# The convolution kernel's tables from ScalarE's functions to polynomials on GpSimd, with later kernel products, twelve weight slots and the last pair's rows turned by TensorE

## The chip, the cores and the metric

The kernel runs on one core of a Trainium2 chip. The metric is the device time of one execution in microseconds (us). Engines are named as in the profile: PE is TensorE, PEld its weight loads, ACT is ScalarE, DVE is VectorE, POOL is GpSimd, SP is SyncE, which only issues DMAs here.

## The reference

x has shape (128, 64, 1024): 128 samples, 64 channels, 1024 times. Two conditional residual layers are added to it.

```python
# layer 0: a small MLP over channels, weights picked per sample
W = W_sess[session_ids]; b = b_sess[session_ids]            # 8 sessions, 64 x 128
h = gelu(einsum('bct,bch->bht', x * cmask, W) + b)          # exact gelu
x = x + (einsum('bht,hs->bst', h, W2) + b2) * tmask
# layer 1: a causal convolution per channel with a kernel made of 64 damped modes
dt = exp(log_dt); A = -exp(log_A_real) + 1j * A_imag
Ct = C * (exp(A * dt) - 1) / A
K = 2 * einsum('hn,hnl->hl', Ct, exp(A * dt * l)).real      # 64 channels x 1024 times
y = causal_convolution(x, K) + x * D
x = x + y * (l < length)
```

## The kernel before

The work has two stages. **Stage 1** runs over 64 pairs of samples; a pair fills 128 partitions (two samples of 64 channels) by 1024 times. For a pair p, SP loads x into one of 12 slots of `xt` and the second sample's weights into one of `NX` = 8 slots of `w_second` (the first sample's come straight from `w_tab`). ACT makes the high fp16 half of x (`split_hi`, line 719; from pair 40 on every second pair's is made by DVE, line 903) and DVE the low half (`split_lo`, line 912), both two pairs ahead. PE multiplies (`hidden`, lines 1093 and 1095, 12 products of 512 columns, the two samples side by side in the rows of the array), ACT applies Gelu with the bias (line 733), PE multiplies by W2 (`output`, line 1105, one pair later), and DVE adds bias and x and leaves the result in `xt` (line 922). SP stores it to `x1_scratch` (line 331).

**Stage 2** runs over 64 channels: 128 samples on the partitions. PE turns the channel's rows (`turn`, line 1147), ACT and DVE split them, and PE does a chunked convolution: a Toeplitz product within chunks of 256 (line 1195), a state over the modes (lines 1172 and 1177) and the carried part (line 1204). The first two channels (`EARLY`) have their rows brought into `xt` in several parts, some from x1_scratch and the last eight samples by copies from `xt` to `xt` (`copy_rows` on SP's queue, `copy_last_rows` on ACT's queue, line 752).

**The tables.** Beside stage 1, POOL works through one long chain. Almost every instruction in it waits for the one before (`link`). It takes the exponential of log_dt and of log_A_real by a polynomial of its own, makes phases and exponents at times 1, 4, 16, 64, 256 (`tab_im`, `tab_re`, `tab_k`, `tab_c`, each 128 x 5 x 64), and then waits for ACT. ACT, between the Gelu of pair 7 and that of pair 8 (`TRIG_PAIR` = 8), computes one Tanh, one Exp and two Sin. POOL goes on to powers, near and far tables, and `far_u` (semaphore `s_gmat`).

**The convolution kernel's first 256 values.** After the hidden products of pair 40 (`K_PAIR`), PE multiplies `far_u` by `emat` for each channel (`kernel_products`, line 1114) into `kpsum`, which lies in the banks that `output` uses; ACT copies it out to `k_raw` (line 724), and PE waits for that copy. SP sends k_raw through memory to turn it (`turn_kernel`, before the stores of pair 42), POOL scales it, DVE splits it at pair 46 (`SPLIT_PAIR`, line 895), SP stores both halves and the zeros behind them (`store_kernel`), and loads the first four Toeplitz tiles at pairs 49 to 52. Then POOL makes the tables of channels 0 and 1 (`make_tables`) and waits for stage 2.

Each engine runs its own instructions in program order; the two DMA queues of SP and ACT take their issues in the order of the code. Semaphores order the engines among each other.

## Time and profile before

| what | value |
|---|---|
| median of 3 runs | 604.48 us (603.85 to 605.9) |
| the profiled execution's own time | 606.26 us |
| its span, first to last instruction | 604.5 us |
| busy over the span: PE, DVE, ACT, POOL | 577.1, 444.9, 401.7, 430.0 us |
| mean granted clock of TensorE | 0.989 of full |
| moved by DMA | 145.93 MB, mean 241 GB/s |

The span is the time from the first to the last instruction of one profiled execution; the own time is what that execution took by the clock that also gives the median. Busy time is a union, so an engine with two instructions in flight counts once. The groups of rows below name an engine, a line of the kernel, the operation, and the tiles that it writes and reads. "[5.06 <-ACT hid L733]" is idle time before an instruction and what ended it.

### The profile page before, as it was taken

Reading aid. Unit: us, or ns where it says so; the run is one execution under the profiler, and the core shown is the slowest. Engines: PE = TensorE matmul, PEld = TensorE weight load, DVE = VectorE, ACT = ScalarE, POOL = GpSimd, SP = SyncE. Lnnn points to the kernel's source line nnn. Section 1 sums busy time; section 2 is a strip of 40 time slices with the busy share of each in tenths; the row PEclk is TensorE's granted clock in tenths of the full one; section 3 lists DMA queues with packets and bytes.
Section 4 is the critical chain, followed back from the end, with each engine's and each line's share of the span. In section 5 each row is a group of like instructions: output and inputs, shape, how many; then the busy total and the mean of one; then the engine's idle time right before and its main releaser. Section 6 shows DMA issues by size and latency. Waiting matters only on the chain.

```text
span 604.5 us, 16995 instructions
## 1 busy us (share of the span) xinstructions
PE 577.1 (95%) x5744; PEld 405.4 (67%) x5744; DVE 444.9 (74%) x809; ACT 401.7 (66%) x703; POOL 430.0 (71%) x538
## 2 busy tenths in 40 slices
PE   6997999999999999799999999999999999999996
PEld 4222232323432222499999999999999999999995
DVE  5584888888699987467777777777777777777774
ACT  3898999999677776355665556655566555665554
POOL 3828999999929000268878788878888788887880
PEclk9997999999999999799999999999999999999999
DMA  6995999999879899946788777877777777887853
GB/s 193 340 310 172 320 314 329 311 330 318 274 219 313 273 291 315 250 159 207 233 225 215 210 217 230 228 208 213 214 230 228 205 213 217 226 214 221 212 121 141
DMA packets 63586, 145.93 MB, mean 241 GB/s; under 512 B 9387, under 2 KB 30646, under 8 KB 63542
## 3 DMA queue, kind: packets, MB, share of 16 engines
q1 hardware_dynamic: 62598, 143.69, 79.0%
q10 hardware_dynamic: 944, 1.68, 0.9%
q8 instruction: 25, 0.41, 0.3%
q14 instruction: 19, 0.16, 0.1%
HBM read 75.90 MB, written 67.27 MB: 237 GB/s over the span
## 4 chain that ended last, share of the span: by engine, by line
PE 76%; ACT 9%; DVE 4%; issue 4%; DMA 4%; SPq 1%; ACTq 0%; DVEq 0%
PE psum L1195 21%; PE psum L1172 11%; PE psum L1204 10%; PE psum L1147 9%; PE psum L1105 9%; PE psum L1093 9%; ACT hid L733 5%; PE psum L1177 4%; ACT xs L719 3%; PE psum L1154 2%; DMA w_second<-w_tab 2%; DVE xs L912 2%; DVE xt L922 1%; DMA x_scratch<-xt 1%; DMA ws_raw<-in_L_cond_W_sess_dram 1%
## 5 line engine op out<-in xcount | busy, mean ns | idle before, releaser
L733 ACT ACTIVATE hid<-psum,bias_all 128x1024 f32<-128x1024 f32 x128 | 135.7, 1111 | 37.0 <-PE psum L1095 30.1
L1195 PE MATMUL psum<-toep,xs 128*128 128x256 f16 (+1 forms) x1536 | 158.6, 246 | 0.0
L791 ACT ACTIVATE state<-psum 128x128 f16<-128x128 f32 x192 | 53.2, 277 | 144.4 <-PE psum L1172 128.8
L1195 PEld LDWEIGHTS psum<-toep,xs 128*128 128x128 f16 x1536 | 131.6, 98 | 10.4
L1105 PE MATMUL psum<-hid,w_sb 128*64 128x512 f32 x512 | 126.2, 614 | 1.6 <-ACT k_raw L724 1.1
L952 DVE SCALAR_TENSOR_TENSOR xs<-psum,xs 128x512 f16<-128x512 f32 x128 | 88.5, 691 | 47.6 <-ACT xs L780 47.6
L912 DVE SCALAR_TENSOR_TENSOR xs<-xt,channel_scale,xs 128x1024 f16<-128x1024 f32 x64 | 89.8, 1403 | 34.8 <-ACT xs L719 34.2
L1093 PE MATMUL psum<-xs,w_tab 64*128 64x512 f16 x384 | 97.6, 390 | 12.8 <-ACT hid L733 7.7
L490 POOL TENSOR_TENSOR gen<-far_u,near_c 128x512 f32 (+2 forms) x66 | 69.1, 1047 | 56.3 <-issue 51.3
L922 DVE SCALAR_TENSOR_TENSOR xt<-psum,b_col,xt 128x512 f32<-128x512 f32 x128 | 91.0, 742 | 13.8 <-PE psum L1105 12.5
L1095 PE MATMUL psum<-xs,w_second 64*128 64x512 f16 x384 | 97.6, 390 | 0.0
L1172 PE MATMUL psum<-xs,in_tab 128*128 128x128 f16 x1152 | 96.3, 220 | 1.0 <-DVE xs L952 0.8
L1093 PEld LDWEIGHTS psum<-xs,w_tab 64*128 x384 | 31.9, 96 | 97.4 <-issue 68.9
L983 DVE COPY_PREDICATED xt<-iota_t,psum 128x512 f32<-128x512 int32 x128 | 93.9, 734 | 0.8 <-ACT psum L796 0.8
L973 DVE SCALAR_TENSOR_TENSOR state<-psum,state 128x128 f16<-128x128 f32 x192 | 54.5, 284 | 52.7 <-ACT state L791 52.7
L491 POOL TENSOR_TENSOR gen<-gen,gen_t 128x512 f32<-128x512 f32 (+1 forms) x66 | 82.9, 1257 | 5.0
L1147 PE MATMUL psum<-ident,xt 128*128 128x128 f32 x512 | 78.6, 277 | 2.2 <-DMA xt<-xt 2.2
L490 POOL TENSOR_TENSOR turn_tab<-turn_hl,ident 128x256 f16<-128x256 f16 x64 | 40.2, 629 | 54.3 <-PE psum L1204 54.3
L780 ACT ACTIVATE xs<-psum 128x512 f16<-128x512 f32 x128 | 75.6, 590 | 3.7 <-PE psum L1147 3.7
L1172 PEld LDWEIGHTS psum<-xs,in_tab 128*128 128x128 f16 x1152 | 75.5, 98 | 3.0 <-issue 1.6
L1105 PEld LDWEIGHTS psum<-hid,w_sb 128*64 128x64 f32 x512 | 31.6, 138 | 67.5 <-issue 64.7
L796 ACT ACTIVATE psum<-psum 128x512 f32<-128x512 f32 x128 | 75.8, 592 | 1.1 <-PE psum L1204 1.0
(153 smaller groups left out, 754.2 us busy)
## 6 DMA issues: line engine op xcount, KB each, us to landing
xt<-in_x_dram SPq DMA_DIRECT2D x64, 512.0 KB, 5.6
x_scratch<-xt SPq DMA_DIRECT2D x128, 256.0 KB, 4.2
out_dram<-xt SPq DMA_DIRECT2D x63, 512.0 KB, 3.0
xt<-x_scratch SPq DMA_DIRECT2D x59, 512.0 KB, 5.1
toep<-k_halves SPq DMA_DIRECT2D x64, 128.0 KB, 5.8
w_second<-w_tab SPq DMA_DIRECT2D x64, 32.0 KB, 4.9
xt<-x_scratch ACTq DMA_DIRECT2D x3, 448.0 KB, 5.6
xt<-x_scratch SPq DMA_DIRECT2D x2, 448.0 KB, 6.2
```

Source lines behind the costliest of these rows:

```text
L490: mul = lambda o, a, b: nc.gpsimd.tensor_tensor(o, a, b, ALU.mult)
L733: nc.scalar.activation(hid[:, p % 2, j, :], flat(hid_banks(p, j)), ACT.Gelu, bias=bias_all[:, 2 * p + j:2 * p + j + 1], scale=UNSCALE).the ...
L912: V.scalar_tensor_tensor(out=xs[:, p % NS, 1, :], in0=xt[:, p % XS, :], scalar=channel_scale[:, p:p + 1], in1=xs[:, p % NS, 0, :], op0=ALU ...
L922: V.scalar_tensor_tensor(out=xt[:, s, cols], in0=mlp_banks[:, half, :], scalar=b2_col[:, 0:1], in1=xt[:, s, cols], op0=ALU.add, op1=ALU.ad ...
L952: V.scalar_tensor_tensor(out=u_lo[:, s % 2, blocks, :].rearrange("p k b -> p (k b)"), in0=turn_bank(q), scalar=SCALE, in1=u_hi[:, s % 2, b ...
L983: V.copy_predicated(xt[:, XO + s % NX, cols], mask[:, cols].bitcast(I32), backwards).then_inc(out_ready, 1)
L1093: M(hid_banks(p, 0)[:, bank, :], w_flat[:, bass.ds(at + weight * HID, HID)], xs[0:H, p % NS, half, cols], start=n == 0, stop=n == 2)
L1095: ins = M(hid_banks(p, 1)[:, bank, :], w_second[H:P, p % NX, weight, :], xs[H:P, p % NS, half, cols], start=n == 0, stop=n == 2)
L1105: ins = M(mlp_banks[j * H:(j + 1) * H, bank, :], w2_sb[:], hid[:, p % 2, j, bank * HALF:(bank + 1) * HALF], start=True, stop=True)
L1147: ins = nc.tensor.transpose(turn_bank(q)[:, b * P:(b + 1) * P], xt[:, XO + s, k * P:(k + 1) * P], ident[:])
L1172: ins = M(state_bank(c), in_tab[:, s % 2, table, b, :], u_halves[half][:, s % 2, PER * c + b, :], start=b == 0 and n == 0, stop=c == 0 and ...
L1195: M(y[:, 0:CHUNK - b * P], u_halves[u][:, s % 2, PER * c + b, :], toep[:, s % NT, half, b * P:CHUNK], start=c % 2 == 0 and b == 0 and n == ...
```

## The change

- Exp and both Sin leave ACT. Tanh stays. POOL computes the half-angle sine by a polynomial in the square (5 factors), the half-angle cosine (6 factors), the sine as their product, and the exponential by a range reduction and 8 factors. Every instruction of it is linked. Later factors (0.25, 0.5) are adapted because `tab_c` now holds twice the sine of the half angle.
- K_PAIR 40 to 48, SPLIT_PAIR 46 to 56, a new TOEP_PAIR 59. `kernel_products` writes four groups of 16 partitions (at 0, 32, 64, 96) in turn, so that k_raw is 128 x 256 in place of 16 x 1024; turn_kernel issues four DMAs in place of one. The zeros are stored at pair 8 (`store_zeros`). Two Toeplitz tiles are loaded in stage 1, two after it.
- `w_second` has NW = 12 slots; weights are loaded 11 pairs ahead in place of 7, twelve before the loop.
- For channel 0, the last pair's two rows are no longer waited for by PE: `turn_first` transposes 126 rows and takes the last two by a product with two columns of the identity from the pair's own slot. Their copy is waited for by DVE later (`c_last`). The rows of pairs 56 to 59 are loaded at pair 61, not 62.

```diff
-        SPLIT_PAIR = 46
+        K_PAIR = 48
+        SPLIT_PAIR = 56
+        TOEP_PAIR = 59
...
-            return 6 if h < EARLY else 2 if h < PARTED else 1
+            return 5 if h == 0 else 6 if h < EARLY else 2 if h < PARTED else 1
...
-                    if p >= 1 and p + NX - 1 < PAIRS:
-                        load_w(p + NX - 1, at[(p - 1) % NX])
-                    if p == SPLIT_PAIR:
+                    if p >= 1 and p + NW - 1 < PAIRS:
+                        load_w(p + NW - 1, at[(p - 1) % NX])
+                    if p == SPLIT_PAIR + 1:
                         store_kernel()
...
-                    if p == PAIRS - 2:
+                    if p == PAIRS - 3:
                         for n in range(PAIRS - NX, PAIRS - 4):
                             sp.wait_ge(*stored(n))
...
                 sp.wait_ge(s_kraw, 1)
-                sp.dma_start(k_dram.rearrange("h (a b) -> a h b", b=TB), k_raw[:]).then_inc(s_kbounce, 16)
-                sp.wait_ge(s_kbounce, 16)
+                for g in range(KG):
+                    sp.dma_start(k_dram[g * HG:(g + 1) * HG].rearrange("h (a b) -> a h b", b=TB),
+                                 k_raw[g * 32:g * 32 + TA]).then_inc(s_kbounce, 16)
+                sp.wait_ge(s_kbounce, 16 * KG)
...
-            for p in range(NX, XS):
+            at = offsets(NX, NW - NX)
+            for p in range(NX, NW):
                 load_x(p)
+                load_w(p, at[p - NX])
...
+            def polynomial(o, a, factors):
+                link(line(o, a, factors[0], factors[1]))
+                for c in factors[2:]:
+                    link(mul(o, o, a))
+                    link(shifted(o, o, c, 1.0))
+            link(mul(tab_k[:], tab_im[:], tab_im[:]))
+            polynomial(tab_c[:], tab_k[:], TWICE_SIN_HALF)
+            link(mul(tab_c[:], tab_c[:], tab_im[:]))
+            polynomial(turns, tab_k[:], COS_HALF)
+            link(mul(tab_im[:], tab_c[:], turns))
+            link(nc.gpsimd.tensor_scalar(tab_re[:], tab_re[:], LOWEST, 0.0, ALU.max, ALU.min))
+            link(line(tab_k[:], tab_re[:], 1.0 / math.log(2.0), MAGIC))
+            link(shifted(tab_k[:], tab_k[:], -MAGIC, 1.0))
+            for part in LN2_PARTS:
+                link(scaled(turns, tab_k[:], -part))
+                link(add(tab_re[:], tab_re[:], turns))
+            polynomial(turns, tab_re[:], [1.0 / math.factorial(n) for n in range(7, -1, -1)])
+            link(shifted(tab_re[:].bitcast(I32), tab_k[:], 127.0, float(1 << 23)))
+            link(mul(tab_re[:], turns, tab_re[:]))
...
-            pool.wait_ge(s_trig, 4)
...
-            act.wait_ge(s_tables, 1)
-            nc.scalar.activation(tab_re[:], tab_re[:], ACT.Exp).then_inc(s_trig, 1)
-            nc.scalar.activation(tab_c[:], tab_im[:], ACT.Sin, scale=0.5).then_inc(s_trig, 1)
-            act.wait_ge(s_trig, 3)
-            nc.scalar.activation(tab_im[:], tab_im[:], ACT.Sin).then_inc(s_trig, 1)
...
-                for h in range(H):
-                    ins = M(kpsum[:, h, :], far_u[:, h, 0, :], emat[:, h, :], start=True, stop=True)
+                for n in range(HG):
+                    for g in range(KG):
+                        h = g * HG + n
+                        ins = M(kpsum[g * 32:g * 32 + TA, n, :], far_u[:, h, 0, :], emat[:, h, :], start=True, stop=True)
...
+            def turn_first(q):
+                rows = 2 * (PAIRS - 1)
+                if q == 0:
+                    pe.wait_ge(c_loaded[0], 16 * parts_of(0))
+                for b in range(NB // 2):
+                    k = q * (NB // 2) + b
+                    block = slice(k * P, (k + 1) * P)
+                    nc.tensor.transpose(turn_bank(q)[:, b * P:b * P + rows], xt[0:rows, XO, block], ident[0:rows, 0:rows])
+                    ins = M(turn_bank(q)[:, b * P + rows:(b + 1) * P], xt[:, (PAIRS - 1) % XS, block], ident[:, 0:H + 1:H],
+                            start=True, stop=True)
+                ins.then_inc(turned, 1)
```

## Rows read from the trace of the kernel before

**Rows 1.** Stretches: us, busy (x) per engine, granted clock, DMA share, GB/s

```profile
58.60:155.20 96.60, 95.43 (x584) 28.92 (x583) 81.64 (x87) 91.60 (x88) 94.20 (x115) 1.00 0.97 319
...
252.10:604.50 352.40, 347.21 (x4278) 329.78 (x4278) 250.03 (x574) 201.59 (x509) 269.45 (x308) 0.99 0.74 208
```

**Rows 2.** Timeline across the tables: start, us, engine, line, operation, idle before

```profile
41.13 0.39 PE L1093 MATMUL psum<-xs,w_tab 64*128 64x512 f16 x1
...
42.54 0.25 ACT L766 ACTIVATE small<-small 128x64 f32<-128x64 f32 x1
...
42.81 1.28 ACT L768 ACT_TABLE_LOAD   x1
...
46.88 1.28 ACT L733 ACT_TABLE_LOAD   x1
...
49.53 0.60 PE L1093 MATMUL psum<-xs,w_tab 64*128 64x512 f16 x1 [5.06 <-ACT hid L733]
...
55.32 0.39 PE L1093 MATMUL psum<-xs,w_tab 64*128 64x512 f16 x1
...
58.59 0.39 PE L1093 MATMUL psum<-xs,w_tab 64*128 64x512 f16 x1
```

**Rows 3.** View of stretches, two microseconds after that wait

```profile
50.00:52.00 2.00, 2.00 (x12) 0.55 (x8) 0.64 (x1) 1.33 (x2) 1.83 (x4) 0.50 0.43 162
```

**Rows 4.** Timeline of POOL around the tables

```profile
29.70 1.50 POOL L495 TENSOR_SCALAR tab_k<-tab_k 128x320 f32<-128x320 f32 x1
...
47.02 0.24 POOL L495 TENSOR_SCALAR small<-tab_im 128x64 f32<-128x64 f32 x1 [12.69 <-ACT tab_im L771]
```

**Rows 5.** Groups of instructions by line: busy us, mean ns, then idle before

```profile
L491 POOL TENSOR_TENSOR tab_im<-tab_im,tab_k 128x320 f32<-128x320 f32 x2 | 1.7, 862 | 0.2
...
L493 POOL TENSOR_SCALAR tab_c<-tab_c 128x320 f32<-128x320 f32 x1 | 0.5, 458 | 0.0
```

**Rows 6.** Timeline of POOL, last step of far_u

```profile
141.86 3.78 POOL L491 TENSOR_TENSOR far_u<-far_u,outer 128x256 f32<-128x256 f32 x4
```

**Rows 7.** Groups on VectorE, 60 to 155 us, POOL busy

```profile
L912 DVE SCALAR_TENSOR_TENSOR xs<-xt,channel_scale,xs 128x1024 f16<-128x1024 f32 x29 | 43.3, 1495 | 14.6 <-ACT xs L719 14.5
L922 DVE SCALAR_TENSOR_TENSOR xt<-psum,b_col,xt 128x512 f32<-128x512 f32 x57 | 40.2, 739 | 0.2
```

**Rows 8.** Groups on VectorE, 200 to 220 us, POOL idle

```profile
L912 DVE SCALAR_TENSOR_TENSOR xs<-xt,channel_scale,xs 128x1024 f16<-128x1024 f32 x7 | 9.0, 1281 | 2.0 <-ACT xs L719 1.9
...
L903 DVE TENSOR_SCALAR xs<-xt,channel_scale 128x1024 f16<-128x1024 f32 x3 | 2.2, 743 | 0.0
```

**Rows 9.** Timeline around the kernel products

```profile
156.58 3.37 PE L1114 MATMUL psum<-emat,far_u 128*16 128x16 f32 x128
...
159.99 1.01 ACT L724 ACTIVATE k_raw<-psum 16x1024 f32<-16x1024 f32 x1 [2.06 <-PE psum L1114]
...
161.05 1.94 PE L1105 MATMUL psum<-hid,w_sb 128*64 128x512 f32 x8 [1.10 <-ACT k_raw L724]
```

**Rows 10.** Waits by engine and line, 186 to 242 us: total, times, longest

```profile
PE psum L1093 <- DMA w_second<-w_tab: 2.0, 2, 1.3
PE psum L1093 <- DVE xs L912: 2.0, 3, 1.1
...
PE psum L1093 <- ACT hid L733: 0.8, 1, 0.8
```

**Rows 11.** Timeline of SyncE's queue: the weights of pair 58

```profile
214.41 0.88 SPq L346 DMA_DIRECT2D w_second<-w_tab  x1
```

**Rows 12.** Timeline of TensorE between the stages

```profile
249.39 1.97 PE L1147 MATMUL psum<-ident,xt 128*128 128x128 f32 x8 [2.25 <-DMA xt<-xt]
252.10 0.80 PE L1172 MATMUL psum<-xs,in_tab 128*128 128x128 f16 x6 [0.75 <-DVE xs L952]
```

**Rows 13.** Timeline of ScalarE's queue between the stages

```profile
244.28 3.40 ACTq L752 DMA_DIRECT2D xt<-xt  x4
```

**Rows 14.** View of stretches, while channel 0 is turned

```profile
250.00:252.00 2.00, 1.35 (x7) 0.95 (x5) 0.69 (x1) 1.11 (x2) 1.92 (x3) 0.50 0.99 299
```

61 lines of the change are left out of this document (39 added, 22 removed).

## The prediction, made before the result was known

> **What bounds the kernel now.** I first read the stretches. In the steady part of stage 1 PE is busy 95.43 us of 96.60, and ACT 91.60; in stage 2 PE is busy 347.21 of 352.40 [rows 1]. So both stages run at PE's pace, and what can be won is what PE loses against that pace. I next read PE's timeline for the start of each pair: undisturbed, 3.27 us from one to the next (55.32 to 58.59) [rows 2]. DMA is also busy, 0.97 at 319 GB/s in stage 1 [rows 1], but a pair takes 3.27 us with it, so it follows. Stage 2 is untouched by the change but for its start. The places where a pair takes clearly longer than 3.27 us are: across the tables (pairs 8 to 10), at the kernel products (pair 40), at pairs 48 to 51 (behind VectorE), at 58, 60 and 61 (weights and a queue), and the passage to stage 2. I take them one by one.
>
> **The tables leave ACT.** Pair 9 starts 8.40 us after pair 8 (41.13 to 49.53), 5.13 too late, after an idle time of 5.06 that ACT ended; the next pair takes 5.79 (to 55.32), 2.52 too much [rows 2]. In the latter the granted clock is 0.50 [rows 3], the 1.2 GHz level, after PE had stood idle. Both go: 7.65 us. Tanh, 0.25 [rows 2], stays between two Gelus, and ACT's slack is 96.60 - 91.60 = 5.0 us over some 29.5 pairs, 0.17 a pair [rows 1], so 0.25 stays lost at most. **Term 1: -7.4** (between -7.65 and -7.0, if DVE's reciprocals behind Tanh cost PE a little more).
>
> From the first table load to the end of the fourth ACT stretch, 42.81 to 46.88 + 1.28 = 48.16, it took 5.35 us, the three functions included [rows 2]. The Trainium skill, "ScalarE: Activation LUTs", section "What ACT_TABLE_LOAD costs", gives 2.66 us for every switch with its drain; three switches would then be some 8.0 us alone, and the removal would bring at least 2.6 us more. The trace does not agree: the measured 5.35 holds it all, and the sum goes by that.
>
> **POOL's chain gets longer.** Added are 41 linked instructions of 128 x 320: 19 with two tensors and 22 with one (counted from the diff). The nearest rows have the same shape: 0.862 and 0.458 us [rows 5]. 19 x 0.862 + 22 x 0.458 = 26.5 us; with 0.1 between linked ones (the 0.2 of idle time before two of them) [rows 5], 41 x 0.1 = 4.1, some 30. The same chain also shows instructions far above their usual time, as one of 1.50 us [rows 4] against 0.458. By one in five of these at +1, I add 7 (bounds 3 and 11): 37 us. The wait of 12.69 us for ACT goes [rows 4], so far_u comes about 25 us later (20 to 29). It is ready now at 141.86 + 3.78 = 145.6 [rows 6], then at 170.6 (166 to 174.6).
>
> Does PE wait for it? The products start at 156.58 now [rows 9], then eight pairs later and by term 1 earlier: 156.58 + 8 x 3.27 - 7.4 = 175.3. So far_u has 4.7 us to spare (0.7 to 9). **Term 2: 0**; the cover is those 4.7 us, and each microsecond beyond is lost whole, because PE's queue holds the output of pair 47 behind it.
>
> What POOL does after far_u (far_v and the turn tables, some 24 us) ends near 195; k_raw comes back from memory some 25 us after the products, near 202, and the tables of channels 0 and 1 take 15 more. Stage 2 starts near 238, so 20 us cover this.
>
> **What POOL does to VectorE.** DVE's low split takes 1.495 us on average while POOL works [rows 7] and 1.281 while it stands still [rows 8], though the instruction is the same. From pair 40 on DVE has in two pairs two low splits, four additions (40.2 / 57 = 0.70 each by their busy time) [rows 7] and one high split of 0.743 [rows 8]: with POOL still, 2.56 + 2.80 + 0.74 = 6.10 in 6.54; with POOL busy, 2.99 + 2.80 + 0.74 = 6.53, and more if the high split is stretched too. Now POOL's two-tensor work ends near pair 40, then it ran on beside pairs 40 to 50. The reserve is about zero there, so I expect 0.25 us in five or six of these pairs, and 0.3 for the extra busy pairs 9 to 15. **Term 3: +1.8** (0 to 4). The lower end is a full cover, the upper the stretching of nearly every high split by 0.5 as well.
>
> **The kernel products.** PE does them in 3.37 us, 26 ns each, then waits 1.10 for ACT's copy of 1.01 (16 x 1024); the output goes on at 161.05, 4.47 after 156.58 [rows 9]. The number of products and their shape stay. The nearest row for their pace is this same one, so I leave 3.37. The copy has 256 columns in place of 1024: between Tanh's 0.25 for 64 columns [rows 2] and 1.01 for 1024, along a straight line, 0.25 + 192 x 0.79 ns = 0.40 (an estimate). **Term 4: -0.6.** The other bound: four groups of columns side by side. Lines 1093 and 1095 run in pairs, so groups can overlap. ACT then ends its Gelu 1.34 us after the start of the products and copies in 0.4: PE goes on after some 1.85 in place of 4.47, -2.6.
>
> The Trainium skill, "TensorEngine Tiling (Array Packing)", weighs both: its section "Instruction Overhead" says that a product costs about 60 cycles however few its columns, and that a small dimension should not be tiled; its section "When to Use Tiling" gives up to four times for at most 32 columns. The first rule leaves the sum at -0.6, the second makes it -2.6; the trace's 26 ns for 16 columns agree with the first, and nothing in it shows four groups of so small a product.
>
> **VectorE's split of the kernel.** Behind it PE waited three times for low splits, 2.0 us in all, with POOL's first tables running beside [rows 10]. It moves to pair 56 with POOL's tables again beside it (near 203 to 218 against pair 56 near 206). It costs the same there, with PE's wait as its price if nothing covers it. **Term 5: 0** (-1.8 to +1).
>
> **Weights and SP's queue.** The weights of pair 58 were issued at 214.41 [rows 11], some 8 us after the result of pair 51 that they stand behind, and PE waited for them; two such waits cost 2.0, and one of 0.8 came through ACT, which stood at the end of pair 59 for the stores of pairs 52 to 55 [rows 10]. With the delays of those pairs around them this is 3.0 us over the 3.27 pace. SP is late because it waits in turn_kernel for the turn, has four DMAs in store_kernel, and then four Toeplitz loads in pairs that also load x and weights. After it, weights are 11 pairs (36 us) ahead, so even 8 us of delay is hidden. turn_kernel has three issues more (some 0.65 each, +2 us) and stands before the stores of pair 50; behind it are the stores of pairs 50 on, the loads of x of pairs 60 to 63 and the weights of 61 to 63. x is loaded ten pairs ahead and needed eight pairs later, 26 us; enough. From pair 54 on SP has only the two stores (1.2 us of 3.27) and catches up 2 us a pair, so the stores of 55 are in time for ACT. Both waits go. **Term 6: -3.0** (-3.2 to -1.4, if ACT's wait stays and half of another returns).
>
> The four more loads of weights before the loop come where SP waits for pair 0's result anyway: 0. The zeros at pair 8, two issues (1.2 us), lie in SP's spare time: 0.
>
> **The passage to stage 2.** PE starts to turn channel 0 at 249.39, having waited 2.25 for the last copy by ACT's queue; the first state product is at 252.10 [rows 12]. The four copies started at 244.28 [rows 13]: the first pair of them needs the same 2.7 us as the last, so it lands near 247.0, and SP's rows of pairs 56 to 59, issued a pair earlier than now, near 247.3 (bound 248.5). PE is free for it at 247.15, after turning the tables. So it starts near 247.5, 1.9 earlier, and pays in the first half 4 products of 2 columns. A product of fp32 comes as two instructions with two weight loads; eight at 26 ns [rows 9] to 0.25 (1.97 / 8, a transpose at half clock [rows 12, 14]) are 0.2 to 2.0. I take 0.1 each, 0.8, near a transpose's weight load at full clock. The second half lies beside ACT's and DVE's split. Half of this 0.8 is given back because the start comes nearer to full clock. **Term 7: -1.5** (+1.1 to -4.2; the lower bound if the granted clock, 0.50 there [rows 14], now stays up because PE stands idle for less, which I put at 2.3 more, a little under the 2.52 of pair 10).
>
> The four Toeplitz tiles: two are now loaded after stage 1 behind the rows of channels 2 to 5. Channel 2 needs its tile some 13 us into stage 2; covered.
>
> **Sum.** -7.4 + 0 + 1.8 - 0.6 + 0 - 3.0 - 1.5 = -10.7. The profiled execution took 606.26, so 595.6 by it; the median of the runs shown is 604.48, 1.8 lower, so 593.8 for the median. I predict **593.8 us**.
>
> **Rivals.**
> 1. *More is won:* the four groups run side by side (-2.0 more) and the clock stays up at the passage (-2.3 more), or one of them. For it: groups overlap at lines 1093 and 1095. Against: 26 ns for 16 columns [rows 9]. Both: 589.5; with VectorE covered, 587.7.
> 2. *VectorE becomes the bound:* POOL's chain and its tables run beside all of pairs 40 to 61. If each high split takes 0.5 more and each low split 0.21, two pairs need 7.0 against 6.54; over 20 pairs that is +4.6 in place of 1.5, and the kernel's split adds 1 to it: 598. For it: 1.495 against 1.281 [rows 7, 8]. Against: in 60 to 155 us PE hardly waited for DVE.
> 3. *POOL comes late to the products:* it ends on the other side. far_u after 175.3 stops PE, and if the stand is long also its clock (2.5 us, as after the 5 us at pair 9). It makes the kernel slower from 10.7 - 2.5 = 8.2 us late on, which is a chain of 50 us in place of 37: each added instruction 1.2 us on average. At 10 us late: 593.8 + 10 + 2.5 = 606. For it: instructions of 1.50 us [rows 4]. Against: most of the chain runs at its usual time. A small lateness, 1 to 5 us, gives 595 to 601 and stays faster.
> 4. *The edits of the queues do nothing:* the waits at 58 to 61 only move, to x or to the stores. Then 596.8.
>
> **How the numbers follow.** The forecast, 590.5 to 597: 0.53. Rival 1 (below 590.5): 0.20. Rival 2: 0.10. Rival 3, small: 0.07, large: 0.05. Rival 4: 0.05. The range takes rival 1 nearly whole and rival 2: **587.5 to 599**. A difference within 0.3% (1.8 us) can't be told from none. Only the large case of rival 3 gives no change or slower: faster 0.95, same 0.02, slower 0.03.
>
> **What would show it.** Pairs 8 to 10 at 3.27 us each and no clock below 1.00 there; ACT without table loads in the loop. POOL's added instructions near 0.9 and 0.5 us and far_u before 175. Line 1114 with 3.4 us and line 724 with 0.4. Between pairs 40 and 50 waits of PE for line 912 of some 1.5 us in sum. No wait for w_second. Line 1147 starting near 238 (249.39 - 7.4 + 1.8 - 0.6 - 3.0 - 1.9 = 238.3). It would be wrong if PE waits at the products, or if line 912 makes PE wait in most pairs from 40 on.

## The result, and the profile after

| | kernel before | changed kernel |
|---|---|---|
| median, first chip | 605.19 us (603.85 to 606.39, 4 runs) | 597.95 us (596.54 to 599.67, 4 runs) |
| ratio | | 0.9882, 95% interval 0.9844 to 0.9921 |
| span of the profiled execution | 604.5 us | 597.1 us |
| mean granted clock | 0.989 | 0.994 |

The change gains 7.2 us. I had forecast 593.8, 10.7 us less than the kernel before; 597.95 lies in the range (587.5 to 599.0), 1 us above the likeliest case's own (590.5 to 597). The interval of the ratio lies below 1, so the gain is clear of noise. Most of what follows asks where those microseconds are. The kernel before has one kept profile, so the tables below compare one execution with one; how much that one varies is not known.

The page of the changed kernel, each engine's busy time over the span and its number of instructions:

```profile
span 597.1 us, 17058 instructions
PE 574.5 (96%) x5760; PEld 404.9 (68%) x5760; DVE 452.1 (76%) x809; ACT 396.1 (66%) x697; POOL 472.1 (79%) x579
```

POOL is busy 42 us longer than before, for the 41 new instructions; ACT 5.6 us less. Those are sums over engines that mostly wait for PE, so they say little about the time. Where each pair of samples starts on PE says more. I took the starts of the first hidden product of each pair (line 1137 now, 1093 before) and subtracted 3.27 us, the pace of an undisturbed pair, from each step:

| loss above 3.27 a pair, us | before | after | change | forecast |
|---|---|---|---|---|
| pairs 9 and 10 (the tables on ACT) | 7.65 | 0.91 | -6.7 | -7.4 |
| pairs 11 to 48 without the products | 1.76 | 4.10 | +2.3 | +1.8 |
| the pair with the kernel products | 4.47 | 3.28 | -1.2 | -0.6 |
| the split of the convolution kernel, with POOL's first tables beside it | 2.17 | 2.96 | +0.8 | 0 |
| weights and SP's queue (58 to 63) | 3.08 | 0 | -3.1 | -3.0 |
| start of pair 63 to the second channel's first state product | 19.32 | 19.71 | +0.4 | -1.5 |

The split is pairs 48 to 51 before (so pair 48's 1.15 is left out of the second row there) and 55 to 63 now. Of its 2.96, 0.25 falls on pair 59 and would count as much in the row below it. The last row is a whole stretch, not a loss: 240.11 to 259.43 before, 232.20 to 251.91 after. The changes add up to -7.5, and the span fell by 7.4. From the passage on, stage 2 is as it was (352.70 us in place of 352.40 [rows 1], from the first state product to the end).

**The tables.** PE's timeline where it stood 5.06 us before [rows 2], with start, duration, and in brackets idle time and what ended it:

```profile
41.05 0.39 PE L1137 MATMUL psum<-xs,w_tab 64*128 64x512 f16 x1
...
42.46 0.25 ACT L813 ACTIVATE small<-small 128x64 f32<-128x64 f32 x1
...
44.65 0.38 PE L1137 MATMUL psum<-xs,w_tab 64*128 64x512 f16 x1 [0.27 <-DVE xs L954]
...
48.50 0.38 PE L1137 MATMUL psum<-xs,w_tab 64*128 64x512 f16 x1 [0.51 <-ACT hid L779]
```

Pair 9 starts 3.60 after pair 8, pair 10 3.85 after pair 9; the clock stays at 2.4 GHz. Pair 9's part is a wait for a low split that took 1.85 us beside POOL's work. Ahead of pair 10 stand the Tanh (0.25) and two reciprocals on DVE; how its 0.58 divides between them and that late split isn't shown.

**POOL.** Its timeline: the first polynomial instruction, the last, the first step that stood in the chain before (there at 47.02 [rows 4]), and the end of far_u:

```profile
32.51 0.72 POOL L512 TENSOR_TENSOR tab_k<-tab_im 128x320 f32<-128x320 f32 x1
...
73.06 0.86 POOL L512 TENSOR_TENSOR tab_re<-outer,tab_re 128x320 f32<-128x320 f32 x1
...
76.08 0.24 POOL L517 TENSOR_SCALAR small<-tab_im 128x64 f32<-128x64 f32 x1
...
173.95 3.78 POOL L513 TENSOR_TENSOR far_u<-far_u,outer 128x256 f32<-128x256 f32 x4
```

The polynomials take 73.92 - 32.51 = 41.4 us, where I had 37. Then the chain that is the same in both kernels takes 101.65 us (76.08 to 177.73) in place of 98.62 (47.02 to 145.64), 3.0 more. far_u is ready at 177.73, not 170.6, and past my bound of 174.6. The groups of the added instructions show how: linked ones of one kind differ, some at their usual time and some about 0.85 us longer (10 of the 22 with one tensor took 1.28 to 1.47, 3 of the 19 with two took 1.71 to 1.96).

```profile
L516 POOL TENSOR_SCALAR outer<-outer 128x320 f32<-128x320 f32 x10 | 9.0, 900 | 0.9
L512 POOL TENSOR_TENSOR outer<-outer,tab_re 128x320 f32<-128x320 f32 x6 | 7.1, 1189 | 0.5
...
L516 POOL TENSOR_SCALAR tab_k<-tab_k 128x320 f32<-128x320 f32 x1 | 0.5, 457 | 0.1
```

**The kernel products.** PE and ACT at pair 48/49:

```profile
178.26 1.30 PE L1160 MATMUL psum<-emat,far_u 128*16 128x16 f32 x128
...
179.63 0.38 ACT L770 ACTIVATE k_raw<-psum 128x256 f32<-128x256 f32 x1
...
180.06 1.08 PE L1149 MATMUL psum<-hid,w_sb 128*64 128x512 f32 x4 [0.51 <-ACT k_raw L770]
...
182.40 1.08 PE L1149 MATMUL psum<-hid,w_sb 128*64 128x512 f32 x4 [1.25 <-DVE xt L964]
```

The products start 0.5 us after far_u is there: the cover that I had put at 4.7 is gone, just not spent. They take 1.30 us in place of 3.37 [rows 9], about 10 ns for each of the 128 instructions (two for each channel's product) in place of 26: the four column groups run side by side. So the output goes on 1.80 after their start in place of 4.47. But its second half stands still for 1.25 us more. The releaser named there, DVE's result of the pair before, had been ready long before; a 16 KB fetch of a queue that carries instructions runs from 180.22 to 181.18, and PE goes on 1.22 us after its end. In run 1 below, where the stop is 1.57, the fetch runs from 177.43 to 178.39, and PE goes on at 179.61, again 1.22 after its end. So PE probably waits for its instructions; that is argued from two profiles, and no run settles it.

**VectorE.** Its groups between 60 and 155 us (before: 1495 and 739 [rows 7]):

```profile
L954 DVE SCALAR_TENSOR_TENSOR xs<-xt,channel_scale,xs 128x1024 f16<-128x1024 f32 x29 | 46.5, 1605 | 11.3 <-ACT xs L765 11.0
L964 DVE SCALAR_TENSOR_TENSOR xt<-psum,b_col,xt 128x512 f32<-128x512 f32 x56 | 39.4, 738 | 0.3
```

The low split is slower by 0.11 us in this execution; the addition that reads PSUM is not. And at the kernel's split, where POOL starts the first tables:

```profile
204.62 3.78 DVE L954 SCALAR_TENSOR_TENSOR xs<-xt,channel_scale,xs 128x1024 f16<-128x1024 f32 x1 [0.64 <-ACT xs L765]
204.94 0.61 POOL L512 TENSOR_TENSOR gen<-far_u,near_c 128x256 f32<-128x256 f32 x1
205.52 0.61 POOL L512 TENSOR_TENSOR gen_t<-far_v,near_s 128x256 f32<-128x256 f32 x1
206.10 0.62 POOL L512 TENSOR_TENSOR gen<-far_u,near_c 128x256 f32<-128x256 f32 x1
206.69 0.63 POOL L512 TENSOR_TENSOR gen_t<-far_v,near_s 128x256 f32<-128x256 f32 x1
207.40 2.28 POOL L513 TENSOR_TENSOR gen<-gen,gen_t 128x256 f32<-128x256 f32 x2
208.32 1.40 DVE L964 SCALAR_TENSOR_TENSOR xt<-psum,b_col,xt 128x512 f32<-128x512 f32 x2
208.60 0.38 PE L1137 MATMUL psum<-xs,w_tab 64*128 64x512 f16 x1 [2.19 <-DVE xs L954]
```

The low split takes 3.78 us, 2.5 more than with POOL still (1.281 [rows 8]), exactly while four two-tensor instructions of POOL follow each other without a link. PE waits 2.19 for it.

**The passage.** PE's timeline between the stages, then ScalarE's queue, then the stretch from 242 us (the 0.50 is the granted clock):

```profile
238.79 0.44 PE L1213 MATMUL psum<-ident,gen 128*128 128x128 f32 x2 [0.85 <-DVE xt L964]
240.96 0.33 PE L1204 MATMUL psum<-ident,xt 126*128 126x126 f32 x1 [1.74 <-DMA xt<-xt]
...
244.40 0.80 PE L1231 MATMUL psum<-xs,in_tab 128*128 128x128 f16 x6
```

```profile
236.37 3.61 ACTq L799 DMA_DIRECT2D xt<-xt  x4
```

```profile
242.00:244.00 2.00, 2.00 (x13) 2.00 (x13) 0.69 (x1) 0.60 (x1) 1.92 (x3) 0.50 0.88 256
```

PE waits 1.74 in place of 2.25 for rows that DMAs bring. The profile names ACT's copy of pair 62, issued at 236.37, but SP's rows of pairs 56 to 59 were issued at 236.25 and count on the same semaphore; in runs 6 and 9 the same wait is put down to those. So which of the two lands last isn't shown here. Then 24 instructions in place of 8 carry PE to the first state product, 3.44 us after in place of 2.71. The clock halves here as it did before [rows 14].

### The profile page after: what moved, and what is told of

The parts are those of the page before. It is cut to its first block, busy times and chain, and to the rows that moved or that the text cites. A ratio compares the mean times of both kernels' runs of the same rounds, so it can differ in the third digit from the quotient of the medians.

```text
span 597.1 us, 17058 instructions
## 1 busy us (share of the span) xinstructions
PE 574.5 (96%) x5760; PEld 404.9 (68%) x5760; DVE 452.1 (76%) x809; ACT 396.1 (66%) x697; POOL 472.1 (79%) x579
## 4 chain that ended last, share of the span: by engine, by line
PE 81%; ACT 7%; DVE 5%; issue 4%; DMA 2%; ACTq 0%; SPq 0%; DVEq 0%
PE psum L1254 21%; PE psum L1149 11%; PE psum L1137 11%; PE psum L1231 11%; PE psum L1263 10%; PE psum L1193 9%; PE psum L1236 4%; ACT hid L779 3%; DVE xs L954 3%; ACT xs L765 3%; PE psum L1213 2%; DVE xt L964 1%; DMA xt<-xt 1%; DMA w_second<-w_tab 1%; DMA ws_raw<-in_L_cond_W_sess_dram 1%
## 5 line engine op out<-in xcount | busy, mean ns | idle before, releaser
L1149 PE MATMUL psum<-hid,w_sb 128*64 128x512 f32 x512 | 124.9, 608 | 2.2 <-DVE xt L964 1.3
L954 DVE SCALAR_TENSOR_TENSOR xs<-xt,channel_scale,xs 128x1024 f16<-128x1024 f32 x64 | 97.9, 1530 | 25.2 <-ACT xs L765 24.5
L1137 PE MATMUL psum<-xs,w_tab 64*128 64x512 f16 x384 | 96.3, 385 | 8.4 <-DVE xs L954 5.4
L1139 PE MATMUL psum<-xs,w_second 64*128 64x512 f16 x384 | 96.3, 386 | 0.0
L1193 PE MATMUL psum<-ident,xt 128*128 128x128 f32 x504 | 76.7, 275 | 0.0
```

What stands on the lines that cost most here:

```text
L954: V.scalar_tensor_tensor(out=xs[:, p % NS, 1, :], in0=xt[:, p % XS, :], scalar=channel_scale[:, p:p + 1], in1=xs[:, p % NS, 0, :], op0=ALU ...
L1137: M(hid_banks(p, 0)[:, bank, :], w_flat[:, bass.ds(at + weight * HID, HID)], xs[0:H, p % NS, half, cols], start=n == 0, stop=n == 2)
L1139: ins = M(hid_banks(p, 1)[:, bank, :], w_second[H:P, p % NW, weight, :], xs[H:P, p % NS, half, cols], start=n == 0, stop=n == 2)
L1149: ins = M(mlp_banks[j * H:(j + 1) * H, bank, :], w2_sb[:], hid[:, p % 2, j, bank * HALF:(bank + 1) * HALF], start=True, stop=True)
L1193: ins = nc.tensor.transpose(turn_bank(q)[:, b * P:(b + 1) * P], xt[:, XO + s, k * P:(k + 1) * P], ident[:])
```

## The experiments

Line numbers shift by a few between kernels. Each of the first eight is one profiled execution; the kernel before took 603.47 on the chip of the first four and 605.81 on that of the next four.

### 1. POOL's polynomials left out

```diff
-            link(mul(tab_k[:], tab_im[:], tab_im[:]))
-            polynomial(tab_c[:], tab_k[:], TWICE_SIN_HALF)
...
-            link(mul(tab_re[:], turns, tab_re[:]))
+            link(nc.gpsimd.tensor_scalar(tab_re[:], tab_re[:], -1.0, 0.0, ALU.max, ALU.min))
+            link(nc.gpsimd.tensor_scalar(tab_c[:], tab_im[:], 1.0, -1.0, ALU.min, ALU.max))
+            link(nc.gpsimd.tensor_scalar(tab_im[:], tab_im[:], 1.0, -1.0, ALU.min, ALU.max))
```

> The changed kernel with 38 of POOL's 41 added instructions left out: the sine, cosine and exponential are not computed, three clamps of the same shape stand in their place (the output is not the reference's). Everything else stays, so this shows what the longer chain costs by its contention with VectorE alone. Theory (POOL stretches DVE's low split, which reads two tensors in SBUF): pairs 9 to 16 run beside the powers' instructions instead and pairs 40 to 48 beside an idle POOL. Of the 2.3 us that pairs 11 to 48 lost more than before, 1.5 to 2.3 come back, and far_u is ready near 141 in place of 177.7. The tables of channels 0 and 1 are made at the same time as now, so the 2.97 us lost at pairs 55 to 58 stay. Rival (the loss comes from the higher pace itself, DMA or ACT, and not from POOL): under 0.7 us come back, and line 954 keeps its mean of 1.6 us in pairs 40 to 48.

595.91 us, span 594.1. far_u is ready at 138.2, 40 us earlier. Pairs 9 and 10 lose 0.38 (0.91 in the changed kernel's profile), 11 to 40 1.44 (2.78), 41 to 48 0.30 (1.32), the products 3.53 (3.28), the kernel's split 2.89 (2.96). VectorE between 150 us and the products, first in the changed kernel (150 to 177 us), then in this one (150 to 173):

```profile
L954 DVE SCALAR_TENSOR_TENSOR xs<-xt,channel_scale,xs 128x1024 f16<-128x1024 f32 x8 | 11.5, 1436 | 1.4 <-ACT xs L765 1.3
```

```profile
L934 DVE SCALAR_TENSOR_TENSOR xs<-xt,channel_scale,xs 128x1024 f16<-128x1024 f32 x8 | 10.5, 1315 | 2.2 <-ACT xs L745 1.9
```

Read against the first profile alone, POOL's longer work would cost 2.4 us in pairs 11 to 48 (4.10 - 1.74). But the later runs, all with the polynomials, lose 2.1 to 2.9 there in ten profiles (2.12 in run 9, the unchanged edit), so the 4.1 was the exception and the polynomials' price is some 0.4 to 1.1 us. Nor does the mean of the low split over 60 to 155 us tell them apart: 1513 ns here, 1605 in the changed kernel's first profile, 1473 to 1560 in the others. At the kernel's split POOL's polynomials cost nothing; that loss comes from its first tables. The stop of PE between the halves of the output is there too, with far_u long ready.

### 2. The products four pairs earlier

```diff
-        K_PAIR = 48
+        K_PAIR = 44
```

> The changed kernel with the products after pair 44 instead of 48 and nothing else changed. Theory (the chain's length sets the earliest pair, the margin at 48 was only 0.5 us): PE reaches the products near 165.2 and waits for far_u until about 177.5, some 12 us, then loses up to 2.5 us more to a lower granted clock; the span grows by 12 to 15 us to 609 to 612, above the kernel before. Rival (far_u came just in time by chance, POOL is faster when PE's pace is lower): the wait is under 8 us and the span is under 606.

608.31 us, slower than the kernel before. In the list of waits one row holds the cause:

```profile
PE psum L1160 <- POOL far_u L513: 13.4, 1, 13.4
```

PE stood 13.4 us for far_u, ready at 175.1, and the granted clock fell to 0.50 while it stood. I had expected a span of 609 to 612; it was 606.0, so part of the stand was paid back (pair 2 started 1.65 us earlier, and pairs 55 to 63 lost 2.7 less). Rival 3's mechanism is real and needs only four pairs: the edit of K_PAIR is what the polynomials live on.

This run also parts the split from POOL's tables. With the products earlier, POOL makes its first tables at 200.62, in pair 51, while the split stays at pair 56. Pairs 52 to 54 lose 2.35 and pairs 55 to 63 only 0.28: the loss goes with the tables.

### 3. Eight weight slots again

```diff
-    NW = 12
+    NW = 8
```

(with the loads before the loop as they were.)

> The changed kernel with 8 weight slots again (weights 7 pairs ahead), everything else kept. The two weight waits and the wait through ACT made 3.0 us before. Theory A (the lead of 11 pairs removed them): waits for w_second of 1 to 3 us return at the pairs after the turn of k_raw, 56 to 63. Theory B (SP is no longer late where weights are loaded, because the Toeplitz loads and the stores of the kernel moved behind the last weights): no wait for w_second, the span within 0.5 us of the changed kernel's 597.1 beside noise, and the slots are worth nothing.

599.62 us, and no wait for w_second at all. The waits of PE from 140 us on begin with:

```profile
PE psum L1158 <- POOL far_u L511: 3.2, 1, 3.2
```

Here far_u was ready only at 179.9, so pair 49 lost 7.13. Pairs 55 to 63 lost 1.23. The waits for weights were gone without the four slots, so something else removed them. That leaves the order of SP's queue: with eight slots the last weights are loaded at pair 56, and store_kernel (57) and the Toeplitz loads (59 on) now come behind them. No run moves these back alone, so this part is argued.

### 4. Channel 0 turned as before

```diff
-            turn_first(0)
-            turn_first(1)
+            turn(0, 0, 0, True)
+            turn(0, 0, 1, True)
```

(and six parts for channel 0, with no c_last.)

> The changed kernel with channel 0 turned as before: six parts, all copies waited for, 8 transposes and no product for the last pair. In the changed kernel the passage from the last pair's hidden product to the first state product takes 12.20 us against 11.99 before. Theory (what is saved by not waiting for pair 63's copy is paid by 16 instructions with full weight loads at half clock): the turn starts 0.8 to 1.5 us later, near 10.0 us after the hidden product of pair 63 in place of 8.76, takes 1.4 us less, and the passage is within 0.5 us of 12.2. Rival (turn_first does save time and only the copies landed late in this profile): the passage is 1.2 us or more longer without it.

599.80 us; PE waited 5.23 for far_u. At the passage:

```profile
242.45 1.11 PE L1190 MATMUL psum<-ident,xt 128*128 128x128 f32 x8 [2.67 <-DMA xt<-xt]
244.71 0.80 PE L1228 MATMUL psum<-xs,in_tab 128*128 128x128 f16 x6 [1.16 <-DVE xs L993]
```

It starts later by the last copy but turns in 1.11 us, all of it before the clock fell at 243.40; the first state product comes 11.96 us after pair 63, against 12.20 with turn_first. No gain from turn_first shows; but that distance varies by 2 us between profiles in which the passage is the same (11.2 to 13.2), so one profile can't exclude the forecast 1.5.

### 5. The kernel products in one group of rows

```diff
-                for n in range(HG):
-                    for g in range(KG):
-                        h = g * HG + n
-                        ins = M(kpsum[g * 32:g * 32 + TA, n, :], far_u[:, h, 0, :], emat[:, h, :], start=True, stop=True)
+                for h in range(H):
+                    ins = M(kpsum[:, h, :], far_u[:, h, 0, :], emat[:, h, :], start=True, stop=True)
```

(k_raw 16 x 1024 and one DMA in turn_kernel, as before the change.)

> The changed kernel with the products in one group of 16 partitions again (k_raw 16 x 1024, one DMA for its turn), still after pair 48. In the changed kernel 128 products took 1.30 us in place of 3.37, the copy 0.38 in place of 1.01, and PE then stood 1.25 us between the two halves of the next output though what it waits for was long there. Theory (four groups of columns run side by side; the idle 1.25 us is PE's instruction stream, used up faster than it is fetched, after 256 instructions in 1.3 us): the products take 3.4 us again, the copy 1.0, and the idle time between the halves of the output is gone or under 0.3 us; pair 49 starts 7.7 us after pair 48 in place of 6.55, if far_u is there in time. Rival for the idle time (a conflict of DVE and PE at the output's banks after the copy): it stays at 1.2 us.

600.76 us, pair 49 13.98 later than pair 48:

```profile
179.81 3.59 PE L1156 MATMUL psum<-emat,far_u 128*16 128x16 f32 x128 [4.20 <-POOL far_u L511]
...
183.44 1.01 ACT L768 ACTIVATE k_raw<-psum 16x1024 f32<-16x1024 f32 x1 [6.56 <-PE psum L1156]
```

3.59 (at half clock; 3.37 before, at full clock) and 1.01 in place of 1.30 and 0.38: the grouping alone makes the difference of 2.1 to 2.3 us in the products and 0.6 in the copy. The run was also meant to try the stop between the output's halves. There is none here, but neither is there one in runs 3, 4 and 6 to 9, which keep the four groups and wait for far_u as this one does, so it says nothing of its cause.

### 6. The quarters of the first tables linked

```diff
+                    if len(parts) == 2:
+                        link(ins)
```

(between the two-tensor instructions of channels 0 and 1's tables, so that POOL waits for each before the next.)

> The changed kernel where, in the tables of channels 0 and 1, POOL waits for each of its quarter-size two-tensor instructions before it issues the next (2 x 4 added waits, 0.1 us each), as in its long chain. In the changed kernel the low split at 204.62 took 3.78 us in place of 1.28 while POOL issued four of them back to back, and PE then waited 2.19 us. Theory (a run of two-tensor instructions on POOL without a gap shuts VectorE's two-tensor instruction out until the gap): the longest line 954 there falls under 2.2 us and pairs 55 to 58 lose 0.5 to 1.5 us in place of 2.97. Rival (POOL's work in sum slows VectorE, gaps do not matter): the loss stays within 0.3 us of 2.97.

600.23 us, again with 5.24 of waiting for far_u. But pairs 55 to 63 lost 0.61; with unlinked quarters they lost 2.96 in the first profile, 2.89 in run 1 and 0.9 to 2.4 in the others with products at pair 48. VectorE beside the same POOL work:

```profile
206.68 1.28 DVE L960 SCALAR_TENSOR_TENSOR xs<-xt,channel_scale,xs 128x1024 f16<-128x1024 f32 x1 [0.41 <-ACT xs L771]
206.84 1.62 POOL L512 TENSOR_TENSOR gen<-far_u,near_c 128x256 f32<-128x256 f32 x1
...
209.98 1.63 DVE L960 SCALAR_TENSOR_TENSOR xs<-xt,channel_scale,xs 128x1024 f16<-128x1024 f32 x1
```

The low split that falls among the four quarters takes 1.28, as alone, and it is POOL's third quarter that takes 1.62 in place of 0.62; the longest low split there, beside the additions, is 1.63, not 3.78. It isn't luck of the timing: the low split began 1.24 us after POOL's first quarter here and 1.0 after it in runs 4, 8 and 9, unlinked, where it took 2.44 to 2.46. The loss called "VectorE's split of the kernel" is POOL's unlinked instructions keeping VectorE off its operands: 4 x 0.61 = 2.4 us of them, and the low split was 2.5 longer than alone. Where it began inside the four (runs 2 to 5 and 7 to 9), it was longer by what was left of them, less 0.2: with 2.35 left (run 2) 2.14 longer, with 1.37 (run 9) 1.18, with 0.66 (run 5) 0.46. The Trainium skill ("SBUF — State Buffer", section "SBUF: two separate sides") says that VectorE and GpSimd share a pair of ports, held by one of them for a whole instruction while the other blocks. The trace agrees that one of the two stands while the other works. It doesn't agree that this goes by whole instructions: in the first profile the low split was under way 0.32 us before POOL's first quarter (204.62 against 204.94), and it was still the one that took 2.5 us longer, past all four.

### 7. Small products of zeros at the passage

```diff
+            keep_busy(14, 5)
             pe.wait_ge(x1_ready, 2 * PAIRS)
             turn_gen(0, 0)
+            keep_busy(30, 5)
             turn_first(0)
```

> The changed kernel with 14 small products into an unused bank after the last output and 30 more before channel 0 is turned, so that PE does not stand idle at the passage. Now the passage from pair 63's hidden product to the first state product takes 12.2 us and the granted clock falls to 0.5 there for 6.8 us. Theory (the clock falls because PE stood idle, and costs about 2.3 us): the clock stays at 1.00, the turn's 24 instructions take 1.9 us in place of 3.4, the first state product comes 11 us after pair 63, and the second channel's first state product 16.5 us after pair 63 in place of 19.7. Rival (transposes and products of 2 columns count as idle too): the clock falls all the same, a little later, and the second channel starts within 0.5 us of 19.7.

597.97 us. The clock at the passage stays at 2.4 GHz where it was 0.50:

```profile
242.00:244.00 2.00, 2.00 (x23) 1.85 (x21) 0.76 (x2) 0.40 (x1) 1.10 (x2) 1.00 0.89 260
```

The second channel's first state product comes 17.73 us after pair 63 (19.71 in the changed kernel's profile, 18.33 in that of run 9), so the clock is worth 0.6 to 2.0 us here. In run 9 it was halved for 3.4 us only (243.29 to 246.70), in the changed kernel's first profile for 6.8, which fits the two figures.

### 8. The last two pairs by PE, with zeros

```diff
-                rows = 2 * (PAIRS - 1)
+                rows = 2 * (PAIRS - 2)
```

(and both pairs' columns from their own slots; 14 and 8 small products.)

> The changed kernel where PE takes the rows of the last two pairs of channel 0 by products (16 in place of 8, 2 columns each), the copies of both are waited for only by DVE, and 14 and 8 small products keep PE busy at the passage. Theory (what PE waits for at the passage is the landing of pair 62's copy, 4.6 us after its issue): the turn starts under 0.8 us after the tables' turn in place of 1.7 later, takes 0.8 us longer for its 8 products more, and with the clock kept the second channel starts 15.5 to 16.5 us after pair 63 in place of 19.7. Rival (the rows of pairs 56 to 59, loaded from memory at pair 61, land no earlier): the turn still waits 1.5 us or more, now for them.

599.80 us. I had expected the second channel's first state product 15.5 to 16.5 us after pair 63. PE's wait fell to 0.2. Without pair 62's copy the last of channel 0's rows lands 7.8 us after the start of pair 63; in the profiles that wait for it, with the products at pair 48, that is 7.5 to 8.9, so this run doesn't show that the copy is what comes last. The turn, now with 32 small instructions among its transposes, takes 5.2 us up to the first state product, and the clock fell at 243.2 in it: the first state product 13.01 us after pair 63, the second channel's 20.57. A loss of 0.8 at least.

### 9 to 12. POOL gets two pairs more, and the gains put together

The eight runs left a question. In six of them PE waited 3 to 5 us for far_u, which was ready near 180 in each, though the changed kernel's own profile shows no wait. So these four ran beside each other on one chip, in five rounds.

```diff
-        K_PAIR = 48
-        SPLIT_PAIR = 56
-        TOEP_PAIR = 59
+        K_PAIR = 50
+        SPLIT_PAIR = 58
+        TOEP_PAIR = 61
```

Run 9 is the changed kernel; 10 has this edit; 11 has it with those of runs 6 and 7; 12 has also eight weight slots and the plain turn.

> The changed kernel as it is, beside the three below on the same chip. Theory A (POOL's far_u, ready near 175 to 180, sets the start of the products): its times spread by 2 us or more, because the start-up of an execution either leaves PE to wait for POOL at pair 49 or not; median near 598, ratio to the kernel before 0.985 to 0.993. Theory B (VectorE's stretching sets the time, POOL is in time): the spread is that of the kernel before, and f1 below is no faster than this one.

> Kernel products, the split and the Toeplitz loads two pairs later (50, 58, 61), nothing else. Theory A: POOL gets 6.5 us more, so PE waits for far_u nowhere and the granted clock doesn't fall at the products; pair 51 costs 3.3 over the pace as in the best profile of the changed kernel, and the median falls by 0 to 2 us, to 596 to 598. Theory B: no change, 598, since the waits for the low splits stay (+2.8, +1.3, +3.0).

> As f1_two_later, and POOL's first tables with linked quarters, and small products of zeros that keep TensorE's granted clock up at the passage. Theory A: the kernel's split costs 0.6 in place of 3.0 us, the passage to the second channel's state product 17.7 in place of 19.7; the gains add up to -4.3 against f1, so 592 to 594, near what was predicted for the change. Rival: they don't add up, because the one that is given free is taken by the next wait (rows of the early channels late in the DMA queues, which f1's later Toeplitz loads share), and it stays at 596 to 598.

> As f2_linked_busy, but with eight weight slots and channel 0 turned as before the change (both parts undone). Theory A (neither part is worth anything, since the queue edits elsewhere remove the waits for weights and the turn waits for a copy of another pair anyway): the same as f2 within 1 us. Rival (they were worth what the prediction gave, 3.0 and 1.5 us, and single profiles hid it): 3 us or more above f2, with waits for w_second in pairs 58 to 63 and a later first state product.

| | median, range of 6 | ratio to before (95%) |
|---|---|---|
| 9, changed kernel | 598.17 (597.11 to 598.98) | 0.9873 (0.9839 to 0.9908) |
| 10, two pairs later | 597.35 (595.12 to 598.53) | 0.9859 (0.9823 to 0.9895) |
| 11, linked and kept busy | 595.99 (594.35 to 601.21) | 0.9856 (0.9811 to 0.9901) |
| 12, and eight slots, plain turn | 596.45 (594.18 to 601.90) | 0.9866 (0.9823 to 0.9910) |

The kernel before took 604.59 there (603.49 to 608.42, 11 runs). The intervals overlap; 11 and 12 have lower medians than 9 by some 2 us, but their highest runs lie above it, so no version can be called better than the changed kernel. Theory A had also said that the changed kernel's times spread by 2 us or more: they spread by 1.9, and those of the kernel before by 4.9. The profiles tell more than the times. The changed kernel in run 9, timeline and clock:

```profile
176.81 2.78 POOL L513 TENSOR_TENSOR far_u<-far_u,outer 128x256 f32<-128x256 f32 x4
...
179.65 1.27 PE L1160 MATMUL psum<-emat,far_u 128*16 128x16 f32 x128 [5.24 <-POOL far_u L513]
```

```profile
180.00:182.00 2.00, 1.51 (x108) 1.10 (x98) 0.00 (x0) 1.03 (x2) 2.00 (x5) 0.50 0.92 293
```

In this execution pair 2 started at 19.61 in place of 21.26, because the start-up went better. PE began pair 48 3.9 us earlier (172.93 in place of 176.86), stood 5.24 us, and went on at half clock; pair 49 started at 185.02, against 183.41 in the first profile. The time is the same, 597.94. So POOL, not PE, sets when pair 49 starts whenever PE is early, and a good start-up is given back there. It isn't the start-up alone: runs 3 and 7 started as slowly as the first profile and waited 3.2. Of the eight profiles with the polynomials and the products at pair 48, seven wait, with far_u ready between 179.5 and 180.3. The first profile is the exception twice over: far_u was there at 177.73, and PE had lost 4.10 in pairs 11 to 48 in place of 2.1 to 2.9. That POOL was quick there because VectorE was slow would fit, but isn't shown. (The products themselves take 1.27 at half clock too.)

Run 10 has no wait for far_u, which is ready 0.5 us ahead (4.3 in run 11, 0.5 in run 12), and the output goes on in one piece:

```profile
181.04 1.23 PE L1160 MATMUL psum<-emat,far_u 128*16 128x16 f32 x128
...
182.78 1.94 PE L1149 MATMUL psum<-hid,w_sb 128*64 128x512 f32 x8 [0.51 <-ACT k_raw L770]
```

Pair 51 starts 5.01 after pair 50: 1.74 over the pace where I had expected 3.3. That is the whole price of the grouped products, 2.7 less than before the change. Pair 63 starts at 229.00 in place of 232.20 (232.54 in run 9). But then:

```profile
PE psum L1204 <- DMA xt<-xt: 2.9, 1, 2.9
PE psum L1137 <- DVE xs L954: 2.8, 2, 2.5
```

The 2.5 is the same collision with the tables, in the high split this time:

```profile
208.96 3.04 DVE L945 TENSOR_SCALAR xs<-xt,channel_scale 128x1024 f16<-128x1024 f32 x1
```

which takes 0.743 alone [rows 8]. With the links of run 11 pairs 55 to 63 lose 0.68 in place of 4.61 (1.49 in run 12), and pair 63 starts at 228.08. And the 2.9 is the wait for channel 0's copy, 1.74 in the changed kernel: the second channel's first state product came 20.75, 20.76 and 21.45 us after pair 63 in runs 10 to 12, against 18.33 in run 9. Since the split and its stores stand 4 us later in SP's queue, they meet the rows of the early channels; that they cause it is argued, not shown. And the small products didn't hold the clock here. In run 11 they ended 0.88 us before channel 0's rows landed, and the clock was halved from 238.64 to 245.47 all the same; in run 12 they ended 2.92 before, and it was halved from 236.90 to 243.73. So what run 7 won at the passage isn't in either time. The stretch from 240 us in run 11:

```profile
240.00:242.00 2.00, 2.00 (x15) 1.86 (x14) 0.69 (x1) 0.47 (x2) 0.99 (x1) 0.50 0.90 251
```

Run 12 lies within 0.5 us of run 11 and has no wait for w_second, so the twelve slots are worth nothing that shows. Its passage is 1.2 us longer to the first state product and 0.7 to the second channel's (14.44 and 21.45 against 13.25 and 20.76); with intervals of some 5 us on both times, turn_first may be worth as much, and that isn't settled.

So theory A held for far_u, for the links and the slots; its sum (592 to 594) was wrong: the rival, that the passage takes back part of it, was right, with the clock as a second cause that it hadn't named.

## Why the prediction was right and wrong

- **What bounds the kernel:** right. PE's losses against 3.27 a pair account for the gain, and the account closes within 0.1 us in the first profile.
- **Term 1, -7.4:** measured -6.7, outside its bounds (-7.65 to -7.0). I had counted Tanh as at most 0.25 and left 0.4 for the reciprocals. They and POOL's work cost 0.91 in all here, and 0.23 to 0.92 over the other profiles, so -7.4 is what the better executions show. The Trainium skill's 2.66 us for each table switch ("ScalarE: Activation LUTs", "What ACT_TABLE_LOAD costs") would by my estimate have made this removal worth at least 2.6 us more; the pairs show 6.7, so the trace of before was the better guide.
- **Term 2, 0:** right in the first profile by luck, and wrong in most. far_u came at 177.73 and not 170.6. 4.4 us of it are the polynomials (1.01 us for each of the 41, not 0.90) and 3.0 the rest of the chain; I had put the long instructions at one in five; the 10.8 us above the plain sum of 30.6 are some 13 of 41, one in three, at 0.85 each. The cover of 4.7 us became 0.5 in one execution and a wait of 3.2 to 5.2 in the seven other profiles of the same chain. Rival 3, the small case, which I gave 0.07, is therefore the usual case, and my own sign of being wrong, PE waiting at the products, was there. It cost little only because PE came early: pair 49 started at 185.0 to 185.7 with four groups, against 183.41. The time lies in the range partly for that reason, and not because the cover held.
- **Term 3, +1.8:** measured +2.3 in pairs 11 to 48, within its bounds. But that profile was at the high end: with 2.1 to 2.9 in ten others the term is +0.4 to +1.1, and run 1, without the polynomials, is back at the level of before (1.74 against 1.76). The mechanism was right, and 1.8 was too much for the usual execution. The other sign of being wrong, waits for line 912 in most pairs from 40 on, did not come.
- **Term 4, -0.6:** mis-sized. I left the pace at 3.37, and rival 1's first half was true: 1.80 from the products to the output against the 1.85 of that bound. Of the gain of 2.7 only 1.2 showed in the profile, since PE then stood 1.25 us between the halves of an output; in runs 10 to 12 it didn't, and 2.5 to 2.7 were there. Of the Trainium skill's "TensorEngine Tiling (Array Packing)", the section "When to Use Tiling" agrees with the trace (up to four times; 3.37 / 1.30 = 2.6), and "Instruction Overhead" doesn't for this case: 10 ns an instruction is less than half of the 60 cycles (25 ns at 2.4 GHz) that it gives as the least.
- **Term 5, 0:** measured +0.8 in the first profile, -1.2 to +0.7 in the seven others with the unlinked split at pair 56. "It costs the same there" held in kind, but whether POOL's four instructions fall on a low split or between two is a matter of a microsecond. Runs 2 and 6 show that the loss isn't the split's: it moves with POOL's tables, and it goes when POOL's quarters are linked.
- **Term 6, -3.0:** measured -3.1. The size was right, the reason half so: run 3 has the waits gone with eight slots, so it wasn't the deeper lead. What is left is the places of SP's other work, which I had listed as the cause of SP's lateness; that is by exclusion.
- **Term 7, -1.5:** this is the step that failed, and in every profile: from pair 63 to the first state product it was 11.99 before, I expected 10.5, and the six profiles with turn_first and the products at pair 48 that change nothing at the passage have 11.2 to 13.2. PE started 8.76 us after pair 63 where it had been 9.28, so 0.5 earlier and not 1.9. The rows that it waits for took 4.6 us from issue (236.37 for the copy of pair 62, 236.25 for SP's rows) to PE's start (240.96), not the 2.7 that I carried over from rows before, and SP's rows were issued 1.4 us earlier against pair 63, not a pair's 3.27. The 16 additional instructions took 0.73 us more to the first state product, where I had left 0.4; and the clock halved as before. Together +0.4 where I had -1.5: 1.9 us, the largest part of the 3.3 by which the sum is off. The next are term 5 (0.8), term 1 (0.7) and term 3 (0.5), less the 0.6 that term 4 gained.

## What to carry to other kernels

Moving work from an engine that blocks the bound one to an idle one pays even when it takes eight times as long there (5.35 us on ACT, 41 on POOL), as long as its consumer is moved too; then check the margin in several executions, because a chain that doesn't depend on the bound engine turns every good start into a wait. When an engine beside it writes back to back, look at who reads the same memory: a link in the idle engine's chain took PE's loss from 0.9 to 4.6 us down to 0.6 to 1.5. And don't credit a DMA that is issued earlier with the transit time of a quieter moment: the DMA engines were 90% busy in the 3 us before channel 0's turn (238 to 241) in the changed kernel, and 69% in the 2.4 us before it (247 to 249.4) in the kernel before. That this made the transit longer is argued.

## What the runs showed of the hardware that I had not expected

- 128 instructions of 128 x 16 by 16 columns (64 fp32 products) take 3.37 us in one group of output rows and 1.23 to 1.36 in four groups in turn; at half clock 3.59 and 1.27 to 1.44. Halving the clock adds about 0.2 us or nothing.
- VectorE's operation with both inputs in SBUF takes 1.28 us alone, 1.47 to 1.6 on average beside POOL's linked work, and 3.78 beside four of POOL's two-tensor instructions without a link between them. Beside linked ones it took 1.28, and one of POOL's stood for 1.0 in its place. One with a single SBUF input goes from 0.74 to 3.04 in the same place. The one that reads PSUM as well stays at 0.74 in all (0.75 at most).
- POOL's own instructions of 128 x 320 come at 0.46 or some 0.85 longer (one tensor), and at 0.86 or 1.71 to 1.96 (two), in one chain.
